# Row sums by ScalarE over a token-row copy of x, and the last two batches in four parts

## The edit

For groups 2 to 7, `sums` and `x_fold` go. Instead a copy of x with tokens on partitions is loaded (`load_tokens`, 108 x 2048 floats a group); ScalarE copies each batch in place with its accumulator on (`sum_rows`, four a group, between query evictions), which gives a column of 108 sums. They are stored to DRAM and read back spread over all 128 partitions (`store_sums`, `spread_sums`), and `mark` reads them from there. Groups 0 and 1 keep the matmul.

The last two batches are cut into four parts, by batch and by the PSUM bank that a head's scores go to. The last half of the queries is ordered by bank, and the first bank's scores are issued once its four query units are there. Each step on the engines has a form for a part (`turn_part`, `add_part`, ...). The results of the four batches ahead of them go from one VectorE instruction each to ScalarE's `clamp` and Pool's `result`; the last two are stored in halves.

```diff
-            MAIN += [("self", n, o) for o in range(FC)] + [("sum", n + 1, 0), ("query", n, 0), ("query", n, 1), ("heads", g, 0),
-                                                           ("query", n, 2), ("query", n, 3), ("heads", g, 1), ("query", n, 4),
-                                                           ("query", n, 5), ("query", n, 6), ("heads", g, 2), ("query", n, 7),
-                                                           ("heads", g, 3)]
+            MAIN += [("self", n, o) for o in range(FC)] + [("query", n, 0), ("query", n, 1), ("heads", g, 0), ("query", n, 2),
+                                                           ("query", n, 3), ("heads", g, 1), ("query", n, 4), ("query", n, 5),
+                                                           ("query", n, 6), ("heads", g, 2), ("query", n, 7), ("heads", g, 3)]
         MAIN += [("self", G - 1, o) for o in range(FC)] + [("query", G - 1, 0), ("query", G - 1, 1), ("heads", G - 2, 0)]
         MAIN += [("query", G - 1, o) for o in range(2, 4)]
         MAIN += [("heads", G - 2, 1)] + [("query", G - 1, o) for o in range(4, 10)] + [("heads", G - 2, 2)]
         MAIN += [("query", G - 1, o) for o in range(10, 12)] + [("heads", G - 2, 3)]
-        MAIN += [("query", G - 1, o) for o in range(12, 16)] + [("heads", G - 1, b) for b in range(GB)]
+        MAIN += [("query", G - 1, o) for o in range(12, 16)] + [("heads", G - 1, 0), ("heads", G - 1, 1)]
+        MAIN += [("part", G - 1, k) for k in range(4)]
+        BY_BANK = [hp for f in range(2) for hp in range(HP) if hp // 2 % 2 == f]
...
+            if half == 1:
+                hp = BY_BANK[hp]
...
+        s_last = adj_b[:].bitcast(F32).rearrange("p (a m) -> p a m", m=32)
+
+        x_last = [x_raw[:, k].rearrange("p c t -> p (c t)")[:, 0:FC * N].rearrange("p (c n) -> p c n", c=FC) for k in range(2)]
+
+        def part_of(k):
+            return 2 + k % 2, k // 2
+
+        def part_s(k):
+            b, f = part_of(k)
+            whole = s[(G * GB - 2) % 3][:] if b == 2 else s_last
+            return whole[:, f * HP // 2 * NB:(f + 1) * HP // 2 * NB]
+
+        def part_red(k):
+            b, f = part_of(k)
+            whole = t_red[(G * GB - 2) % 3] if b == 2 else count
+            return whole[:, f * HP // 2 * NB:(f + 1) * HP // 2 * NB]
+
+        def part_w(k):
+            b, f = part_of(k)
+            return w[b % 2][:, f * HP // 2 * NB:(f + 1) * HP // 2 * NB]
...
-                    sp.wait_ge(x_paired, (g - 1) * 2 + h + 1)
+                    if g <= 2:
+                        sp.wait_ge(x_paired, (g - 1) * 2 + h + 1)
                 sp.dma_start(x_raw[:, h].rearrange("p c (b r) -> p c b r", b=2),
                              xrT[g, :, :, 2 * h:2 * h + 2, :]).then_inc(raw_full[h], 16)
+
+            def load_tokens(g):
+                if g == 2:
+                    sp.wait_ge(w_split, LOADS - FC)
+                else:
+                    sp.wait_ge(rows_summed, (g - 2) * GB)
+                sp.dma_start(x_tok[0:R].rearrange("p b f -> p (b f)"), xrow[g]).then_inc(tok_full, 16)
+
+            def store_sums(g):
+                sp.wait_ge(rows_summed, (g - 1) * GB)
+                sp.dma_start(sum_dram, row_sum[0:R, :]).then_inc(rows_stored, 16)
+
+            def spread_sums(g):
+                sp.wait_ge(rows_stored, (g - 1) * 16)
+                if g == 2:
+                    sp.wait_ge(sums_done, 2)
+                else:
+                    sp.wait_ge(onehot_done, g)
+                sp.dma_start(x_sum[:], sum_dram.rearrange("r b -> (r b)").partition_broadcast(P)
+                             ).then_inc(rows_full, 16)
...
+            def store_part(k):
+                b, f = part_of(k)
+                sp.wait_ge(result_last, k + 1)
+                sp.dma_start(out[(G - 1) * GB + b, :, 2 * f:2 * f + 2], x_last[b % 2][:, 2 * f:2 * f + 2]
+                             ).then_inc(stored[b % 2], 16)
...
+            load_tokens(2)
...
+            store_sums(2)
+            spread_sums(2)
...
+                if g + 3 < G:
+                    load_tokens(g + 3)
+                if n == G:
+                    sp.wait_ge(x_split, 2 * G)
+                    for k in range(2):
+                        sp.dma_start(x_last[k], xT[PARTS + k]).then_inc(last_full[k], 16)
...
+                    store_sums(g + 3)
+                if n < G:
+                    store(g, 2)
+                if g + 3 < G:
+                    spread_sums(g + 3)
+            for k in range(4):
+                store_part(k)
...
+            def scores_part(f):
+                g = G - 1
+                pe.wait_ge(q_kept, (g + 1) * HP + (f + 1) * HP // 2)
+                pe.wait_ge(s_done, PARTS)
+                for r in range(4):
+                    hp = r // 2 * 4 + f * 2 + r % 2
+                    for k in range(2):
+                        i = PARTS + k
+                        for j in range(4):
+                            to = (j ^ flip(hp, k)) * MP
+                            mm = nc.tensor.matmul(
+                                aff[k][to:to + M, f, r * N:(r + 1) * N], kT[j * MP:(j + 1) * MP, hp, i * M:(i + 1) * M],
+                                qT[j * MP:(j + 1) * MP, hp, (2 + k) * N:(3 + k) * N], start=True, stop=True)
+                mm.then_inc(aff_done, 2)
...
-                if n < G - 1:
-                    sums(n + 1)
...
-            for o in range(HP + 4, 2 * HP):
+            queries(n, HP + 4)
+            scores_part(0)
+            for o in range(HP + 5, 2 * HP):
                 queries(n, o)
-            scores(n, 2)
             attend(n, 0)
+            scores_part(1)
             attend(n, 1)
-            attend(n, 2)
-            attend(n, 3)
+            for k in range(4):
+                attend_part(k)
...
+            def sum_rows(g, b):
+                act.wait_ge(tok_full, (g - 1) * 16)
+                if g > 2 and b == 0:
+                    act.wait_ge(rows_stored, (g - 2) * 16)
+                nc.scalar.activation(x_tok[0:R, b], x_tok[0:R, b], ACT.Copy, accum_out=row_sum[0:R, b:b + 1]
+                                     ).then_inc(rows_summed, 1)
...
+                sum_rows(2, o - 4)
...
+                if g + 3 < G:
+                    sum_rows(g + 3, 0)
...
+                    if g + 3 < G:
+                        sum_rows(g + 3, o - 3)
...
-            for o in range(5, HP + 4):
+            for o in range(5, HP + 3):
                 query_out(n, o)
+            clamp(g, 2)
+            query_out(n, HP + 3)
             exponent(n, 0)
+            query_out(n, HP + 4)
             exponent(n, 1)
-            for o in range(HP + 4, 2 * HP):
+            clamp(g, 3)
+            for o in range(HP + 5, 2 * HP):
                 query_out(n, o)
-            exponent(n, 2)
-            exponent(n, 3)
+            exponent_part(0)
+            exponent_part(1)
+            clamp(n, 0)
+            clamp(n, 1)
+            exponent_part(2)
+            exponent_part(3)
...
+                if g >= 2:
+                    dve.wait_ge(rows_full, (g - 1) * 16)
+                    total = x_sum[:].rearrange("p (r b) -> p b r", b=GB)
+                else:
+                    dve.wait_ge(sums_done, g + 1)
+                    total = main_bank(("sum", g, 0))[:, 0:REST].rearrange("p (b r) -> p b r", b=GB)
...
+            def turn_part(k):
+                b, f = part_of(k)
+                dve.wait_ge(aff_done, PARTS + 2 * (f + 1))
+                if b == 2:
+                    dve.wait_ge(w_done, PARTS - 2)
+                else:
+                    dve.wait_ge(adj_step, G * 2 * 5)
+                nc.vector.transpose(part_s(k).rearrange("p a m -> p (a m)"), aff[b % 2][:, f]).then_inc(s_done, 1)
...
+            def result_part(k):
+                b, f = part_of(k)
+                dve.wait_ge(sf_added, PARTS + k + 1)
+                dve.wait_ge(last_full[b % 2], 16)
+                slot = x_last[b % 2][:, 2 * f:2 * f + 2]
+                own = sf[(G - 1) % 2][:, :, b, :].rearrange("p (c q) n -> p q c n", q=2)[:, f]
+                nc.vector.scalar_tensor_tensor(out=slot, in0=own, scalar=0.0, in1=slot, op0=ALU.max, op1=ALU.add
+                                               ).then_inc(result_last, 1)
...
-            result(g, 2)
             top(n, 1)
             add_heads(g, 3)
             total(n, 0)
-            result(g, 3)
             invert(n, 0)
             total(n, 1)
             invert(n, 1)
+            turn_part(0)
+            turn_part(1)
             turn_weights(n, 0)
             turn_weights(n, 1)
-            turn_scores(n, 2)
-            turn_scores(n, 3)
+            top_part(0)
+            top_part(1)
             add_heads(n, 0)
-            top(n, 2)
-            result(n, 0)
-            top(n, 3)
+            turn_part(2)
+            turn_part(3)
+            total_part(0)
+            invert_part(0)
+            total_part(1)
+            invert_part(1)
             add_heads(n, 1)
```

(162 more changed lines are left out.)

8 lines of the change are left out of this document (1 added, 7 removed).

## The computation

```python
row_zero = v.sum(-1) == 0
q_exp = jnp.where(row_zero[..., None], 0.0, q[:, None, :])
self_feat = jnp.concatenate([v, q_exp], axis=-1) @ W_self.T + b_self
output = self_feat
kv = self_feat[:, :20]
for d in range(2):
    A = adj if d == 0 else jnp.swapaxes(adj, 1, 2)
    A = A[:, :, :20, :]
    mask, bias = A.sum(-1) > 0, A @ w_bias + b_bias
    qh = (self_feat @ Wq[d].T + bq[d]).reshape(B, N, 16, 32)
    kh = (kv @ Wk[d].T + bk[d]).reshape(B, 20, 16, 32)
    aff = jnp.einsum('bnhd,bmhd->bnhm', qh, kh) / np.sqrt(32)
    aff = jnp.where(mask[:, :, None, :], aff, NEG) + bias[:, :, None, :]
    w = jax.nn.softmax(aff, axis=-1)
    out_t = jnp.einsum('bnhm,bmf->bnhf', w, kv)
    output = output + jnp.einsum('bnhf,hgf->bnhg', out_t, Wout[d]).reshape(B, N, F) + bout[d]
return v + jax.nn.relu(output)
```

## Baseline

| | |
|---|---|
| time, median of 3 runs | 425.86 us (425.66 to 428.42) |
| profiled execution: its own time, its span | 425.75 us, 423.9 us |
| busy: TensorE, VectorE, Pool, ScalarE | 403.8, 290.9, 260.4, 186.3 us |
| share of the chain that ended last: TensorE, Pool, VectorE | 92%, 3%, 1% |
| busy TensorE in 316 to 360 us, 360 to 393 us, 400 to 424 us | 44.00 of 44, 31.80 of 33, 7.80 of 24 us |
| Pool's result, 128 x 512, mean of 26 | 1.388 us |
| granted clock of TensorE, 316 to 360 us, 400 to 424 us | 1.00, 0.69 |

### Profiler output for the unedited kernel

The page is one execution under the profiler, slowest core; times in us unless marked ns, Lnnn a source line. Parts: engine busy times, 40 slices in busy tenths (PEclk is TensorE's granted clock), DMA queues, the critical chain, the costliest instruction groups (busy, mean ns, idle before and its releaser), DMA issues.

```text
span 423.9 us, 11237 instructions
## 1 busy us (share of the span) xinstructions
PE 403.8 (95%) x4820; PEld 337.9 (80%) x4820; DVE 290.9 (69%) x394; ACT 186.3 (44%) x298; POOL 260.4 (61%) x205
## 2 busy tenths in 40 slices
PE   8999999999999999999999999999999999989922
PEld 7799988887888779777877787788778777879921
DVE  2675337219047886888588768958895888686986
ACT  4448293353345434542553364346334542543410
POOL 5361038302446975795779569947995793665752
PEclk9999999999999999999999999999999999999985
DMA  7870295530430345134614460453155211402213
GB/s 240 297 236 2 86 320 157 175 122 0 122 97 2 92 119 164 46 91 122 182 25 134 109 176 25 119 156 121 29 147 172 71 51 50 149 4 100 92 43 118
DMA packets 36112, 48.36 MB, mean 114 GB/s; under 512 B 8792, under 2 KB 21080, under 8 KB 36064
## 3 DMA queue, kind: packets, MB, share of 16 engines
q1 hardware_dynamic: 36064, 47.66, 37.1%
HBM read 35.32 MB, written 11.01 MB: 109 GB/s over the span
## 4 chain that ended last, share of the span: by engine, by line
PE 92%; POOL 3%; DVE 1%; issue 1%; DMA 1%; ACT 0%; SPq 0%; POOLq 0%
PE psum L361 27%; PE psum L362 25%; PE psum L363 25%; PE psum L490 7%; PE psum L509 5%; PE psum L459 1%; PE psum L448 1%; POOL kv_lo L1042 1%; DMA xk_raw<-in_xkT_dram 1%; PE psum L411 1%; POOL s L1051 1%; POOL s L1059 1%; POOL xk_lo L1075 1%; POOL w L1068 0%; DVE s L838 0%
## 5 line engine op out<-in xcount | busy, mean ns | idle before, releaser
L361 PE MATMUL psum<-sf_hi,wq_hi 128*128 128x512 f32 (+1 forms) x288 | 108.8, 378 | 1.1 <-DVE sf_lo L827 1.1
L362 PE MATMUL psum<-sf_lo,wq_hi 128*128 128x512 f32 (+1 forms) x288 | 105.5, 366 | 0.0
L363 PE MATMUL psum<-sf_hi,wq_lo 128*128 128x512 f32 (+1 forms) x288 | 105.3, 365 | 0.0
L653 ACT ACTIVATE qT<-psum,bq_c 128x512 f32<-128x512 f32 (+1 forms) x72 | 45.8, 639 | 87.8 <-PE psum L363 87.4
L1008 POOL TENSOR_TENSOR x_lo<-x_raw,x_hi 128x864 fp32r<-128x864 f32 x16 | 38.9, 2432 | 46.2 <-ACT x_hi L610 46.2
L361 PEld LDWEIGHTS psum<-sf_hi,wq_hi 128*128 128x128 f32 x288 | 54.2, 188 | 16.1 <-issue 5.0
L363 PEld LDWEIGHTS psum<-sf_hi,wq_lo 128*128 128x128 f32 x288 | 54.3, 189 | 9.1
L838 DVE STREAM_TRANSPOSE s<-psum 128x1024 f32<-128x1024 f32 x32 | 39.1, 1227 | 31.9 <-PE psum L490 31.9
L362 PEld LDWEIGHTS psum<-sf_lo,wq_hi 128*128 128x128 f32 x288 | 54.3, 189 | 7.8
L1068 POOL TENSOR_TENSOR w<-s,t_red 128x640 f32<-128x640 f32 x32 | 40.7, 1275 | 26.9 <-DVE t_red L854 26.9
L1051 POOL TENSOR_TENSOR s<-s,comb 128x640 f32<-128x640 f32 x32 | 49.7, 1555 | 8.9 <-DVE s L838 8.6
(11 more groups left out here) (90 smaller groups left out, 755.2 us busy)
## 6 DMA issues: line engine op xcount, KB each, us to landing
x_res<-in_xT_dram SPq DMA_DIRECT2D x32, 256.0 KB, 2.6
out_dram<-x_res SPq DMA_DIRECT2D x32, 256.0 KB, 3.0
x_raw<-in_xrT_dram SPq DMA_DIRECT2D x16, 432.0 KB, 4.1
adj_a<-in_adj_dram SPq DMA_DIRECT2D x8, 440.0 KB, 4.2
adj_b<-in_adj_dram SPq DMA_DIRECT2D x8, 440.0 KB, 4.2
v_dram<-v_out SPq DMA_DIRECT2D x20, 128.0 KB, 2.6
v_bd<-v_dram SPq DMA_DIRECT2D x32, 80.0 KB
stage<-in_WkT_dram SPq DMA_DIRECT2D x8, 256.0 KB, 5.4
```

What stands on the lines that cost most here:

```text
L361: nc.tensor.matmul(ps, a_hi(c), b_hi(c), start=(c == 0), stop=False)
L362: nc.tensor.matmul(ps, a_hi(c), b_lo(c), start=False, stop=False)
L363: mm = nc.tensor.matmul(ps, a_lo(c), b_hi(c), start=False, stop=(close and c == FC - 1))
L653: nc.scalar.activation(qT[:, hp, toks], main_bank(("query", g, o))[:, 0:toks.stop - toks.start], ACT.Identity, bias=bq_c[:, hp:hp + 1]).th ...
```

## A guess before measuring

TensorE was taken to bound the groups and the elementwise chain the tail. From 425.9 us, 2 us for the groups and 3 us for the tail were subtracted, giving 420.9 us, range 417.0 to 424.5.

## Timing with the edit

Faster: a run takes 1.5% less time than it did.

The kernel after takes 419.42 us (median of 6 runs, 418.49 to 421.31) against 425.93 us before (6 runs, 425.61 to 428.61). The ratio is 0.9851, with a 95% interval of 0.9828 to 0.9873: 6.5 us, or 1.5%, faster.

A forecast was written before the change was run, and what follows sets the result against it.

The forecast's parts named there:

- the removal of a 0.82 us sum matmul: Groups, between last self matmul and scores: the sum takes at most 0.89 of 2.61 us; the matmuls take 5 us.
- 0.35 us a group, 2 us in all: Groups: TensorE, freed of the sum, waits for VectorE's low half, so six groups gain only about 2 us.
- Pool's freed time lies off the path: Groups: freed Pool time, like ScalarE's new row sums, was thought off the path; no gain was counted for it.
- a wait of 1.1 us for the low half: First query matmul, kernel before: its only such wait, 1.1 us, put down to the last group, which has no sum.
- the last pair's softmax start about 4 us earlier on Pool, in quarters: Tail: the first half starts on Pool near 402 us, behind the first pair's weights, instead of 406.24.
- the last result end 3.3 us earlier, rounded to 3: Tail: the last result ends at 418 us instead of 421.34, counted as 3 us earlier.
- One us of waits: Tail on Pool: 1 us of waits added to 8.45 us of work and two 1.4 us results; last weights about 414.
- the part behind the weights: Tail: turn, heads and result behind the last weights shrink from 4.9 us to about 4 for a quarter.
- The other side: Every group waits 1.1 us for 0.82 saved; moved results delay Pool's tail 3 us: about 430.5 us; slower by over 1%: 0.05.
- Off the path, as said: Groups: ScalarE's new row sums were thought to lie off the path; no cost was counted for them.

## Review

### Why the prediction was right, and which of its terms were not

**The outcome.** The prediction was 420.9 us in a range of 417.0 to 424.5; the kernel takes 419.42 us. The main cause is two gains of about the same size, in different stretches: in the profiles the six groups whose row sums moved became 4.1 us shorter (283.6 to 279.5 us between the first and the last closing matmul of the self features), and the stretch behind them 4.1 us shorter (53.6 to 49.5 us). The groups are shorter because TensorE lost the sum matmul and Pool the folds, which held up the chain beside it, at once; the stretch behind them because the last pair's softmax runs in parts and half of it starts earlier. Each gain was there by itself: with the row sums alone the groups took 280.3 us, with the new end alone the end took 49.9 us. The profiled execution lost 3.1 us at its start, which other kernels with the same start did not.

**The groups: the size about right, by luck, and the mechanism wrong.** The prediction took the removal of a 0.82 us sum matmul as the gain, cut to 0.35 us a group, 2 us in all, because the queries would then wait for VectorE's low half, and added that Pool's freed time lies off the path. That last step failed. When Pool kept folding x, with the sum matmuls gone and the new row sums in place, the groups took 283.4 us, 0.2 us less than with the matmuls, and TensorE waited for the low half in five of the six groups, 0.35 to 1.39 us each; the kernel took 422.01 us. So the matmuls' removal by itself brought nearly nothing, less than predicted, and taking the folds off Pool as well brought 2.6 us: without them the low half came 0.65 us earlier in the group that I read, and TensorE did not wait there. From the closing matmul to the first query matmul the six groups took 17.3 us before, 17.1 us with the folds kept and 12.9 us after. Two chains of about equal length ran side by side, and the change shortened both. How much of it shows differs between executions: the kernels with these groups gained 1.9 to 4.1 us there in their profiles, and by the medians the row sums are worth 1.8 us (alone, 425.75 to 423.93) to 3.1 us (on top of the new end, 422.47 to 419.42). The predicted 2 us lie in that span, but for a gain of another origin.

**How a fold off the path reached the path.** In the five groups read, Pool's fold of 1.1 us fell on a VectorE instruction of 128x80, which then took 1.08 us instead of 0.30. The transfer of its result stands in the same DMA queue ahead of the store of a result, and that store had to land before the residual of a later batch could be loaded into its buffer (4.1 us from store to load). Pool's result waited for this residual, ScalarE's fill of the neighbours' features for the result, and the add, shift, exponential and low half came behind. With four residual buffers instead of two, the folds still on Pool and the small instruction still at 1.08 us, the kernel took 418.15 us instead of 422.01 us, and about the same without the folds (418.56 us). The buffer as the way is shown by this; the small instruction as its first step is read from the timelines only.

**A row misread.** The prediction put a wait of 1.1 us for the low half down to the last group, because that group has no sum matmul. In the trace 0.85 us of it lies in the first group, which has its sum matmul but no scores behind it to cover the wait, and the other 0.26 us in a middle group, at 213 us; the last group has none. The forecast of how a group without its sum behaves was therefore borne by a row about something else; with the window given, the row would have said so.

**The end: mechanism right, size a little short.** The prediction had the last pair's softmax start about 4 us earlier on Pool, in quarters, and the last result end 3.3 us earlier, rounded to 3. Its times must be compared from the last closing matmul on, since the groups' gain lies ahead of them. So counted, Pool's first add was put at 31.7 us and came at 32.3, the last weights were put at 43.7 and ended at 43.8, and the last result was put at 47.7 and ended at 47.3; before it was 51.0. One us of waits was too much, for Pool stood idle 0.1 us between the first add and the last weights, and the part behind the weights took 3.55 us, not 4. Against that, halves cost more than half on Pool: 0.87 us for an add of 128x320 against 1.56 for 128x640. The rest of the 4.1 us in the profile, 0.4 us, lies between the last result and the span's end. With the first bank's scores held back behind all queries, the last result came 1.8 us later, counted from the last closing matmul, and 1.9 us of the gain remained: the early start has about half, the cutting with the moved results and the new order the other.

**The other side.** The way in which the prediction could have failed was that waits in the groups and the results moved to Pool would eat the gain. A wait of 1.6 us for the low half did show in one group of the kernel with the first bank's scores held back, which has the same groups; whether such waits make part of the spread of the kernel after (418.49 to 421.31 us) was not tried. The results moved to Pool cost little: one of them, from 410.43 us on, held Pool's next weights for half a microsecond (the inverse was there at 411.11, they began at 411.65), and the last ran behind the last weights.

**Off the path, as said.** ScalarE's 24 row sums take 0.62 us and 0.19 us for the accumulator's read, 19 us in all, and the view of their tile lists no engine that waited for them. The DMA queue did wait, 18.4 us in six places, for the stores of the sums before it read them back; what that costs was not tried.

### What to carry to other kernels

Before a matmul is taken out, look for the second chain that ends where it ends, and follow it back through buffers and queues: work on a slack engine may set when a store goes out, and so when a buffer comes free. If a load waits for the store of the same buffer, the store's landing time is on that chain, and a further buffer may be worth as much as the work removed: here 3.9 us, once the sum matmuls were gone and with the folds still running. With the matmuls in place, TensorE waited only 0.3 us for that chain in these groups, so there the buffer would have had little to give. Of two equal chains, shortening one alone brings little. And times of a late stage are compared from a common event, or the gain of an earlier stage is counted twice. A sum of waits in a table is not a place: give the window before a wait is put down to a stage.

### What the runs showed of the hardware that was not expected

- A VectorE instruction of 128x80 with two SBUF inputs, 0.30 us by itself, took 1.07 to 1.08 us in the five groups of the kernel before that I read, each with Pool's 1.1 us fold beside it, and ended within 0.1 us of the fold's end. The Trainium skill (GPSIMD Engine Reference, Specifications) says that Pool shares its SBUF interfaces with VectorE and contends with VectorE instructions that have two SBUF inputs; the trace agrees, with these numbers.
- The load that waits for a store of 256 KB went out 3.9 to 4.1 us after the store, in the groups read; the median from issue to landing of these stores was 3.0 us in the kernel before. The Trainium skill (DMA: Bandwidth & Descriptors, Anatomy of one DMA) gives 2.0 us and the bytes at 436 GB/s for a transfer issued by Pool, an estimate of 2.6 us for this size; the transfers here come from another queue, and the trace's time is longer.
- The 0/1 matrix made from the sums in SBUF, read in another order, took 0.93 us on VectorE, against 0.60 us from PSUM before; the view of its line lists no engine that waited for it.
